# Router logits and prefix counts in the head transposes' PSUM bank, with a one-product entry of the maxima

## The diff under test

The router's logits and prefix counts are written to the free half of bank 2 (`logit_b`, `prefix_b`) and no longer to bank 7. The output projection now waits for the residual that read bank 7 last, and no longer for the slots. The logits wait for the copies of the head transposes, and the head transposes for the slots of three batches before. TensorE makes the prefix counts behind the transposes of the last group of heads instead of ahead of the last projection, and VectorE computes the slots behind the last rotation instead of ahead of it. In the cross attention the maxima enter by one product over 512 columns that comes first, and the two score products add to it. The shared expert's pairs use banks 0, 1, 4, 5, 3, 6, 0, 1, with the waits that belong to them.

```diff
@@ -474,12 +474,12 @@
                     pe.wait_ge(xs["exp"], 4 * b + unit - 1)
                 for n, h in enumerate(heads_of(unit)):
                     bank = t_b[unit % 2][:, n]
+                    nc.tensor.matmul(bank.rearrange("p (t l) -> p t l", t=2), head_sel[:, h],
+                                     max_t[:].unsqueeze(1).to_broadcast([3 * XH, 2, XL]), start=True, stop=False,
+                                     skip_group_check=True)
                     for t in range(2):
-                        nc.tensor.matmul(bank[:, t * XL:(t + 1) * XL], k_stack[:, j, h, t * P:(t + 1) * P],
-                                         q_stack[:, j, h], start=(t == 0), stop=False, skip_group_check=True)
-                    for t in range(2):
-                        last = nc.tensor.matmul(bank[:, t * XL:(t + 1) * XL], head_sel[:, h], max_t[:],
-                                                start=False, stop=(t == 1), skip_group_check=True)
+                        last = nc.tensor.matmul(bank[:, t * XL:(t + 1) * XL], k_stack[:, j, h, t * P:(t + 1) * P],
+                                                q_stack[:, j, h], start=False, stop=(t == 1), skip_group_check=True)
                 last.then_inc(xs["tscores"], 1)
 
             def weigh_values(pe, b, u, par):
@@ -681,12 +681,15 @@
 
             pj_b, tp_b, pt_b, s_b, o_b, m_b = (banks[:, 0], banks[:, 1]), banks[:, 2], banks[:, 3], \
                 (banks[:, 4], banks[:, 5]), banks[:, 6], banks[:, 7]
+            logit_b, prefix_b = tp_b[:, H:H + E], tp_b[:, H + E:H + 2 * E]
 
 
             def pe_head_transpose(pe, b):
                 pe.wait_ge(fs["zr"], b + 1)
                 if later(b):
                     pe.wait_ge(fs["ht"], 2 * b)
+                if later(b, 3):
+                    pe.wait_ge(fs["slot"], 3 * b - 8)
                 for t in range(KT):
                     last = nc.tensor.transpose(tp_b[:, t * P:(t + 1) * P], zr[:, t * P:(t + 1) * P], ident)
                 last.then_inc(fs["htp"], 1)
@@ -750,7 +753,7 @@
             def pe_out(pe, b, lo, hi):
                 if lo == 0:
                     if later(b):
-                        pe.wait_ge(fs["slot"], 3 * b - 2)
+                        pe.wait_ge(fs["resid"], 7 * b - 5)
                     else:
                         pe.wait_ge(fs["wo"], 16)
                 pe.wait_ge(fs["ot"], 4 * b + hi // GQ)
@@ -767,16 +770,17 @@
 
             def pe_logits(pe, b):
                 pe.wait_ge(fs["rt"], 2 * b + 2)
+                pe.wait_ge(fs["ht"], min(2 * b + 6, 2 * NB) if isinstance(b, int) else 2 * b + 6)
                 for t in range(KT):
-                    last = nc.tensor.matmul(m_b[:, 0:E], xf_of(b)[:, t], gate_sb[:, t], start=(t == 0), stop=(t == KT - 1))
+                    last = nc.tensor.matmul(logit_b, xf_of(b)[:, t], gate_sb[:, t], start=(t == 0), stop=(t == KT - 1))
                 last.then_inc(fs["logit"], 1)
 
             def pe_prefix(pe, b):
 
                 pe.wait_ge(fs["route"], 8 * b + 8)
                 pe.wait_ge(fs["rexp"], b + 1)
-                nc.tensor.matmul(m_b[:, 0:E], before16[:], mask16[:], start=True, stop=False)
-                nc.tensor.matmul(m_b[:, 0:E], ones16[:], counts16[:], start=False, stop=True).then_inc(fs["prefix"], 1)
+                nc.tensor.matmul(prefix_b, before16[:], mask16[:], start=True, stop=False)
+                nc.tensor.matmul(prefix_b, ones16[:], counts16[:], start=False, stop=True).then_inc(fs["prefix"], 1)
 
 
             def act_copy_scaled(dst, src, w, done):
@@ -830,7 +834,7 @@
 
             def act_route(act, b):
                 act.wait_ge(fs["rmax"], b + 1)
-                nc.scalar.activation(rexp[:], m_b[:, 0:E], ACT.Exp, bias=rneg[:], accum_out=rsum[:]
+                nc.scalar.activation(rexp[:], logit_b, ACT.Exp, bias=rneg[:], accum_out=rsum[:]
                                      ).then_inc(fs["rexp"], 1)
 
 
@@ -904,7 +908,7 @@
 
             def dve_router_max(dve, b):
                 dve.wait_ge(fs["logit"], b + 1)
-                nc.vector.tensor_reduce(rneg[:], m_b[:, 0:E], AX.X, ALU.max, negate=True).then_inc(fs["rmax"], 1)
+                nc.vector.tensor_reduce(rneg[:], logit_b, AX.X, ALU.max, negate=True).then_inc(fs["rmax"], 1)
 
             def dve_choose(dve, b):
 
@@ -936,7 +940,7 @@
                 R = 8 * b
                 dve.wait_ge(fs["prefix"], b + 1)
 
-                nc.vector.tensor_tensor(both[:, 0], m_b[:, 0:E], col["region"], ALU.add).then_inc(fs["slot"], 1)
+                nc.vector.tensor_tensor(both[:, 0], prefix_b, col["region"], ALU.add).then_inc(fs["slot"], 1)
                 dve.wait_ge(fs["slot"], 3 * b + 1)
                 dve.wait_ge(fs["route"], R + 8)
                 nc.vector.tensor_tensor(prod[:], both[:].unsqueeze(2).to_broadcast([P, 2, TOPK, E]),
@@ -1009,7 +1013,7 @@
                     in_=blank[:], in_offset=None).then_inc(s_bl[u], 16)
 
 
-            bank_of = (0, 1, 2, 4, 5, 3, 6, 0)
+            bank_of = (0, 1, 4, 5, 3, 6, 0, 1)
 
             def pe_shared_up(pe, m, half):
 
@@ -1019,19 +1023,19 @@
                         pe.wait_ge(fs["cs"], 15 * NB)
                         pe.wait_ge(s_xa[0], 16)
                     elif m == 2:
-                        pe.wait_ge(fs["ht"], 2 * NB)
+                        pe.wait_ge(fs["exp"], 16 * (NB - 1) + 12)
                     elif m == 3:
-                        pe.wait_ge(fs["exp"], 16 * (NB - 1) + 12)
+                        pe.wait_ge(fs["exp"], 16 * NB)
                     elif m == 4:
-                        pe.wait_ge(fs["exp"], 16 * NB)
+                        pe.wait_ge(fs["pt"], 4 * NB)
                         pe.wait_ge(s_xa[1], 16)
                     elif m == 5:
-                        pe.wait_ge(fs["pt"], 4 * NB)
+                        pe.wait_ge(fs["ot"], 4 * NB)
                     elif m == 6:
-                        pe.wait_ge(fs["ot"], 4 * NB)
+                        pe.wait_ge(fs["sout"], 1)
                     elif m == 7:
                         pe.wait_ge(fs["rt"], 2 * NB)
-                        pe.wait_ge(fs["sout"], 1)
+                        pe.wait_ge(fs["sout"], 2)
                 for t in range(KT):
                     last = nc.tensor.matmul(banks[:, bank_of[m], half * H:(half + 1) * H].rearrange("p (b s) -> p b s", b=2),
                                             gu[:, E, t, half * I:(half + 1) * I], xf_pair[:, t, 2 * m:2 * m + 2],
@@ -1186,14 +1190,14 @@
                     if prep:
                         pe_project(pe, b + 1, 4)
                     pe_weigh(pe, b, u, 2)
-                    if route:
-                        pe_prefix(pe, b - 1)
                     if last:
                         pe_shared_up(pe, 2, 0)
                         pe_shared_up(pe, 2, 1)
                     if prep:
                         pe_project(pe, b + 1, 5)
                     pe_probs_transpose(pe, b, 3)
+                    if route:
+                        pe_prefix(pe, b - 1)
                     pe_out(pe, b, 0, HQ - GQ)
                     pe_weigh(pe, b, u, 3)
 
@@ -1424,10 +1428,10 @@
                         dve_rotate(dve, b + 1, 3)
                     if head:
                         dve_norm_rows(dve, b + 2)
+                    if prep:
+                        dve_rotate(dve, b + 1, 4)
                     if route:
                         dve_slots(dve, b - 1, 1 - u)
-                    if prep:
-                        dve_rotate(dve, b + 1, 4)
 
                 nc.vector.memset(counts[:], 0.0).then_inc(fs["init"], 1)
                 nc.vector.memset(tick_v[:], 0.0).then_inc(fs["init"], 1)
```

## The computation

```python
# x: (16, 128, 256), ctx: (16, 128, 256)
# 1. cross attention: 8 heads of 16 channels; positions are the 256 columns
qh, kh, vh = (a.reshape(B, 8, 16, 256) for a in (layernorm(x), ctx, ctx))
sm = softmax(einsum('bhdq,bhdl->bhql', qh, kh) / sqrt(16))
x = x + tanh(g_xattn) * gamma * einsum('bhql,bhdl->bhdq', sm, vh).reshape(B, 128, 256)

# 2. per batch, on hidden = layernorm(x)
h = rmsnorm(hidden, ln1_w)
q, k, v = h @ wq, h @ wk, h @ wv            # 16 query heads, 4 key/value heads of 128
o = softmax(causal(rope(q) @ rope(k).T / sqrt(128))) @ v
y = hidden + o @ wo
xf = rmsnorm(y, ln2_w)
probs = softmax(xf @ gate_w.T)              # 32 experts
sel = top_k(probs + bias_e, 4); rw = probs[sel] / sum(probs[sel])
moe = sum over sel of rw * ((silu(xf @ weg) * (xf @ weu)) @ wed)
shared = (silu(xf @ wsg) * (xf @ wsu)) @ wsd
x = x + tanh(g_ffn) * (y + moe + shared)
```

## Baseline

| quantity | value |
|---|---|
| time, median of 3 runs | 1058.64 us (1051.78 to 1061.64) |
| profiled execution, its own time | 1055.65 us |
| its span, mean granted TensorE clock | 1053.8 us, 0.948 |
| busy over the span: PE, PEld, DVE, ACT, POOL | 873.4, 637.7, 680.5, 377.1, 487.0 us |
| stretch 100 to 170 us (cross attention): PE, DVE busy, granted clock | 64.79, 49.08 of 70 us, 0.90 |
| stretch 500 to 600 us (attention loop): PE, DVE busy, granted clock | 90.30, 78.27 of 100 us, 0.98 |
| period of one batch in the loop, by two starts of line 939 | 499.89 and 532.05 us |
| VectorE in one batch of the loop: start of its first maximum, end of its last rotation one period on | 507.57 us; 504.48 us, or 536.64 us |

### Profiler output for the unedited kernel

How to read it: one execution, slowest core, us unless ns; L and a number is a source line. 1 busy time by engine, 2 the same in 40 slices (tenths; PEclk the granted TensorE clock), 3 DMA queues, 4 the chain that set the end, 5 groups by cost and what they waited for, 6 DMA issues and landing times.

```text
span 1053.8 us, 20199 instructions
## 1 busy us (share of the span) xinstructions
PE 873.4 (83%) x5861; PEld 637.7 (61%) x5862; DVE 680.5 (65%) x1579; ACT 377.1 (36%) x1176; POOL 487.0 (46%) x664
## 2 busy tenths in 40 slices
PE   1799999996798898888988889888998789899920
PEld 0244444443587777777877778777776567777710
DVE  5477676773677867688777786877854343333336
ACT  1133333332133442334433343343444244445410
POOL 7344344410223554545554455555555366666620
PEclk9999898898999999999999999999999899999975
DMA  7766655652900111101110011010221844333356
GB/s 210 186 166 170 168 140 140 160 170 70 315 31 6 47 36 36 41 25 40 40 40 35 25 40 40 35 39 27 76 81 63 232 134 128 118 114 123 113 180 219
DMA packets 77826, 106.96 MB, mean 101 GB/s; under 512 B 11206, under 2 KB 60621, under 8 KB 77520
## 3 DMA queue, kind: packets, MB, share of 16 engines
q1 hardware_dynamic: 61248, 74.14, 25.3%
q0 software_dynamic: 10560, 24.80, 6.5%
q10 hardware_dynamic: 5968, 7.42, 2.3%
HBM read 62.73 MB, written 47.77 MB: 105 GB/s over the span
## 4 chain that ended last, share of the span: by engine, by line
PE 27%; DVE 20%; issue 13%; POOL 10%; DMA 3%; ACT 1%; POOLq 1%; DVEq 1%; ACTq 0%; SPq 0%
PE banks L758 11%; POOL y_rows L1595 7%; DVE r_sin L855 7%; PE banks L717 6%; PE banks L731 3%; PE banks L747 2%; DVE r_cos L855 2%; DMA out_x<-p_t 2%; DVE zr L840 2%; POOL tick_p L617 2%; DVE fnegmax L866 1%; DVE both L916 1%; POOL x_rows L999 1%; PE banks L728 1%; ACT pr L815 1%
## 5 line engine op out<-in xcount | busy, mean ns | idle before, releaser
L974 POOL TENSOR_TENSOR gu<-r_cos,r_sin 128x512 f32<-128x512 f32 x80 | 102.0, 1275 | 228.6 <-DVE r_sin L855 228.6
L758 PE MATMUL banks<-wo_sb,gu 128*128 128x256 f32 x512 | 127.4, 406 | 25.0 <-DVE both L939 25.0
L717 PE MATMUL banks<-h_t,wq_sb 128*128 128x128 f32 x1024 | 128.8, 279 | 6.2 <-DVE r_sin L855 6.1
L758 PEld LDWEIGHTS banks<-wo_sb,gu 128*128 128x128 f32 x512 | 101.7, 204 | 43.3 <-DVE both L939 28.3
L717 PEld LDWEIGHTS banks<-h_t,wq_sb 128*128 128x128 f32 x1024 | 119.4, 192 | 11.5 <-DVE r_sin L855 10.5
L327 DVE TENSOR_REDUCE negmax<-banks 128x2 f32<-128x512 f32 x128 | 84.7, 685 | 64.4 <-PE banks L446 62.7
L549 ACT ACTIVATE probs<-banks 128x1024 f32<-128x1024 f32 x64 | 65.5, 1024 | 149.3 <-PE banks L481 149.3
L1595 POOL DMA_INDIRECT y_rows<-y_out,wkv_sb x96 | 95.9, 999 | 39.9 <-POOL tick_p L617 35.4
L855 DVE TENSOR_TENSOR r_sin<-banks,tab 64x512 f32<-64x512 f32 x160 | 110.2, 689 | 5.0
L1271 PE MATMUL banks<-gu,xt_t 128*128 x384 | 102.5, 390 | 0.8 <-DVE hid L1519 0.6
L815 ACT ACTIVATE pr<-banks,fnegmax 128x128 f32<-128x128 f32 x256 | 90.7, 369 | 31.6 <-DVE fnegmax L866 31.6
(11 more groups left out here) (174 smaller groups left out, 1635.5 us busy)
## 6 DMA issues: line engine op xcount, KB each, us to landing
wkv_sb<-x_rows SPq DMA_DIRECT2D x96, 129.0 KB, 2.1
x_rows<-blank SPq DMA_DIRECT2D x32, 258.0 KB, 4.6
wo_sb<-y_rows SPq DMA_DIRECT2D x16, 512.0 KB, 4.7
q_stack<-q_dram SPq DMA_DIRECT2D x32, 192.0 KB, 3.8
k_stack<-k_dram SPq DMA_DIRECT2D x32, 192.0 KB, 4.0
dn<-in_wed SPq DMA_DIRECT2D x1, 4096.0 KB, 22.7
k_dram<-k_parts SPq DMA_DIRECT2D x48, 64.0 KB
q_dram<-q_parts SPq DMA_DIRECT2D x48, 64.0 KB
```

The lines of the kernel that those rows point to most:

```text
L717: last = nc.tensor.matmul(pj_b[c % 2][:, j * S:(j + 1) * S], w[:, t, at:at + D], h_t[:, t], start=(t == 0), stop=(t == KT - 1))
L758: last = nc.tensor.matmul(m_b[:, 0:H], o_t[:, h], wo_sb[:, h], start=(h == 0), stop=(h == HQ - 1))
L974: nc.gpsimd.tensor_tensor(dst.rearrange("p h s -> p (h s)"), r_cos[:], r_sin[:], ALU.add).then_inc(fs["rope"], 1)
```

## Measured

New time over old: 0.944, so faster.

The kernel after takes 999.48 us (median of 4 runs, 998.34 to 1000.50) against 1060.14 us of the kernel before beside it: a ratio of 0.944, 95% interval 0.9403 to 0.9476. All comparisons here are between fast executions; one of the kernel before, of 4770.85 us beside the experiments, is left out of them as slow.

The account below looks back on a forecast made before the run. The prediction took TensorE to set the pace of both changed stages. From 1058.6 us it took 36 us for the loop, 1 us for the cross attention and 0 us for the shared expert: 1021 us, range 1006 to 1041.

Parts of the forecast that it names:

- The waits of the loop: Self-attention loop: projection no longer waits for slots, prefix finds its mask done; 2.7 us a batch, 38 of 38.9 us.
- VectorE as the next bound: Self-attention loop: VectorE's work spans about 29 us, nearly the new period of 29.4; takes 3 us back, leaving 35 to 36.
- the mis-sized term: Cross attention: one 512-column product has as many columns and operand-height changes; only a hidden weight load goes; 1 us.
- The way to the slower side: Cross attention: wider 24-row product leaves TensorE longer at the lower clock, costing 50 us, total 1072 us; slower given 0.03.

## Review

### Why the prediction was wrong: the clock was priced on the wrong side

**The main cause.** The change made the kernel 61 us faster (1060.1 to 999.5 us, ratio 0.944), mainly for two reasons; the forecast was 1021 us, 36 us for the loop's waits and 1 us for the cross attention. The larger is that TensorE no longer waits in the attention loop for the router's slots and choice mask, 38.9 us in the trace before, of which about 33 us reached the end. The other is that TensorE's granted clock no longer falls to half in the attention loop and in the cross attention. The clock's share was measured nearly by itself: with the old order and the old banks, but products that nobody reads in TensorE's gaps, the kernel took 1036.5 us against 1059.9 us, 23 us less. So the step that failed is the clock: the prediction gave its falls no term in the loop (12 us measured) and gave the whole cross attention 1 us (13.0 us measured, 9 of them falls). Beside these two, the error in the loop's waits is small (36 us forecast, about 33 measured).

**The waits of the loop: right.** The prediction argued that projection, transposes, prefix and output projection would follow each other 2.7 us earlier in every batch, and that a batch would take 29.4 us in place of 32.16. It took 29.34 to 29.71 us, and the wait for the slots is no longer listed. That the mask is ready when the prefix is asked for was right too: that wait went from 13.9 to 0.4 us. With the bank moved but prefix and slots left in their old order a batch took 30.55 us and the kernel 1010.1 us: both parts of the change count.

**VectorE as the next bound: right in kind, small in size.** The prediction took 3 us of the 38.9 back because VectorE's work of a batch spans about 29 us, nearly the new period, and forecast 35 to 36 us for the loop's waits. Of the 45.1 us that the loop and its tail became shorter, seven falls of the clock at 1.69 us are about 12, which leaves 33 us for the waits, so nearly 6 us of the 38.9 came back instead of 3. They are where the prediction looked for them: TensorE's waits for VectorE's rotation grew from 6.1 to 12.4 us. In the kernel after the chain that ended last runs through VectorE for 21% and TensorE for 20% (20% and 27% before). One operation of the slots, beside which a rotation on GpSimd now runs, takes 1.28 to 1.38 us in 14 of 16 batches where it took 0.42 to 0.44 us in 15 of 16; the loop's batch is the forecast one all the same.

**The clock in the loop: the term that was left out.** The prediction took 32.16 us as the batch before. Six of the loop's batches took 33.84 us, because the clock fell in them, and a seventh fall lay in its tail; a mean clock of 0.98 over 100 us had hidden them. At 1.69 us each the six are 10 us, which the forecast sum lacks; with the tail's they are 12.

**The cross attention: the mis-sized term, 1 us forecast and 13.0 us measured.** The prediction said that weight loads are hidden under the product before, which the rows it cites do not show, and that only a hidden one goes. For the wide product that was right: with the order of the products turned and the two narrow ones kept, the batch was already 12.45 us, and the wide one took it to 12.43. But at a change of operand height the first weight load is not hidden: the next product starts 0.32 us behind the pair before, against 0.23 us without a change. The prediction counted these changes as equal in number and overlooked that one of them moved into a wait; that wait, for the maxima, also became 0.10 us shorter. Together that gave 0.23 us a batch, 2.8 us over the 12 plain ones. The larger rest were three falls of the clock, 3 us each, which went at the same time.

**The way to the slower side: the wrong sign.** The prediction feared that the 24-row product would leave TensorE longer at the lower clock, and named beside it the stretch with a granted clock of 0.90. That stretch showed a cost that the change could remove. What the engine did before the clock fell was to wait 0.47 us a batch for the maxima; when that wait was 0.37 us, or filled with products, no fall was seen in the stage, and when it was made 0.57 us in the kernel after, falls came back (four in the profiled execution) and the time rose from 999.5 to 1011.6 us. The Trainium skill, "TensorE: Matmul & The Clock Gate", section "What's actually happening", says that the throttled state is the default and activity releases it. The rows agree in that the granted clock has only the levels 1.00 and 0.50 within a stretch of steady work, and that more products in the gaps kept the upper one.

**What stays open.** A fall did not begin inside a wait, but 0.6 to 2.6 us into the work behind it, and the same wait is followed by a fall in one batch and by none in another. Chance it is not: with the loop's old waits kept, each of four traces has seven falls there, three batches in a row, three without, three in a row again, and one near the loop's end; in the cross attention, where falls come, it is every third or fourth batch. What makes this pattern was not tested. The kernel before with its wait made longer, 0.67 us, kept its three falls and one near the end, and did not clearly gain more of them (ratio 1.0036, 0.9995 to 1.0078). So the runs show that TensorE's idle time in these waits decides whether falls come at all; which batch they hit, and how much idle time a stage may have, they do not show: the loop held its clock with 1.15 us of waiting ahead of the prefix counts alone, and lost it with that wait at 1.00 us and 1.87 us for the slots beside it. Whether bank, order or fill would free a kernel with other gaps was not tried.

### What to carry to other kernels

Read the granted clock in short stretches before a change to TensorE's waits is priced: a mean of 0.95 to 0.98 can be a full clock with a few falls to half, and a change that closes small waits may return them on top of the waits themselves (here some 20 us beside the 33 us of the waits). A bank that is shared by steps of different stages ties their order together; a free half of another bank, and then a later place in the program for what nobody waits for, removed both waits. Where products of different operand height alternate, let the run begin behind a wait with the odd height, so that one change costs nothing; here that was about 0.1 us a batch.

### What the runs showed of the hardware that was not expected

- Filling waits with useless bf16 products made the kernel 2.2% faster (1036.5 against 1059.9 us), with the loop's plain batch unchanged at 32.16 us.
- At a change between 128-row and 24-row operands a product started 0.09 us later than without one (0.32 against 0.23 us), its weight load beginning with it and not 0.11 us ahead.
- The clock fell in stages in which TensorE is idle for only some 10% of the time: in the cross attention with listed waits of 0.47 and 0.57 us a batch of 12.66 us. With 0.37 and 0.57 us it held.
- A batch with a fall costs 3.05 us more in the cross attention and 1.69 us more in the loop.
- Kernels without falls in the steady batches of both stages repeat closely: 998.3 to 1000.5 us after and 1035.8 to 1037.5 us with filled waits, against 1051.8 to 1068.1 us before, whose mean granted clock went from 0.949 (1052.9 us) to 0.939 (1064.9 us) from one execution to the next.
